# Five written-out queues, a bank table and the transfer order replaced at once in a two-layer cross-attention kernel

## Chip, cores and metric

One Trainium2 chip, all 8 of its cores. Each core computes 2 of the 16 batch entries by itself; the cores don't talk to one another. The metric is the device time of the slowest core, in microseconds (us).

## The reference

Two layers run one after the other on 16 entries of 128 rows x 512. `x` are the latents, `ctx` the context.

```python
# layer 0 (16 heads of 32)
h = concat([ctx, x], axis=1)                      # 256 rows
q = x @ q_w + q_b ; k, v = split(h @ kv_w + kv_b)
a = softmax(where(mask, q @ k.T / 32, -inf)) @ v
o = rmsnorm(a @ out_w + out_b + x) * w
y = gelu(o @ w1 + b1) @ w2 + b2 + x               # w1: 512 x 2048
# layer 1 (32 query heads, 8 key heads of 16)
q = y @ Wq + bq ; k = ctx @ Wk + bk ; v = ctx @ Wv + bv
a = softmax(q @ k.T / 4 + add_mask) @ v
out = layernorm(a @ Wo + bo + y) * gamma + beta
```

## The kernel before

All products are made in three passes (`PASSES`): every fp32 operand is split in a high part, rounded to TensorE's fp32r format, and a rest (value minus high part); high x high, high x rest and rest x high are added up in PSUM.

**Weights** come in 34 numbered units of up to 512 KB. SP loads a unit into one of 4 `raw` buffers (`load`, line 336; a load waits until the rest of the unit four back is made). POOL rounds its high part into a ring of 6 slots (`rounded_by_pool`, line 279, which also waits in `wait_slot` until the slot's last reader is through), and the DVE subtracts it for the rest (`rest_of_unit`, line 290). The semaphore `split` counts the rests, so they are made in the order of the units. The units in order: 4 for the queries and 4 for the keys of layer 0 (each with a quarter of the transposed inputs), 2 for V, 2 for O, 1 for layer 1's V (V1), 16 for the MLP (even ones w1, odd ones w2, a pair for two of the 16 column chunks `f`), then 1 for layer 1's K (K1), 2 for its Q and 2 for its O.

**Attention** is cut in pieces `n`: 0 to 3 are layer 0, 4 to 7 layer 1 (entry `n // 2 % 2`, half `n % 2` of the heads), each with four PSUM banks `j`. A piece goes through: `scores` (PE, line 882 inside), `mask` (DVE: adds the mask, negates, takes the row minimum, line 601), `exp` (ACT, line 480, with row sums), `probs` (PE transposes, line 897), `copy_probs` (ACT line 488 or DVE line 617), `reciprocal` (DVE), `widen` (POOL, line 385: spreads the reciprocals), `inverse` (PE transposes, line 904, then ACT copies, line 495), `attend` (PE, line 924 or 931), `attended` (DVE multiplies, line 626; POOL splits in high part and rest, lines 395 and 397; the DVE does it for some). `output` (line 957) multiplies by O's unit; an entry takes two calls, one for each half, after `residual` (line 945) has put the residual in the bank. `an_hi` and `aT_ready` count the split pieces.

**Between the attentions**: `square` (ACT) and `root` (POOL) make the RMS factor, `rms_scaled` (DVE) the normed rows, `turn` (PE, line 980) and `turned`/`turned_rest` their transposes nT. `value1` and `key1` are layer 1's V and K from the context and need nothing of layer 0. The MLP is `up(f)` (line 315 or, for f = 0, line 973), `gelu(f)` (ACT, line 511), `middle(f)` (DVE: high part and rest, lines 700 and 702), `down(f)` (line 315), with 4 buffers (`GS`) for gelu's result and 4 for its parts. Then the residual, `turn("yT")`, `query1` and pieces 4 to 7; at the end the layer norm (lines 659 to 669) for each entry, with its root on POOL.

Each engine works through a queue written out by hand and strictly in order. `FILLS` is the order in which the 8 PSUM banks are filled; from it `BEFORE` derives for each fill how often its bank must have been drained. `stay_awake` (line 935) issues matmuls whose result nobody reads: 6 before `turn("nT", 1)` and 2 before each of six half `scores` of pieces 5, 6 and 7 (`scores_awake`). In the MLP the order is `up(f + 2)`, `down(f)`. `key1` is issued in two halves, each behind one `turn("yT", e)`.

Of the kernel before, what the change touches and what calls it, by code (L numbers as in the profile page):

```python
# [22 lines left out]
ALU = mybir.AluOpType  # L23
# [5 lines left out]
P = 128  # L29
# [25 lines left out]
MLP_UNIT = V1_UNIT + 1  # L55
K1_UNIT = MLP_UNIT + FC
Q1_UNIT = K1_UNIT + 1
# [14 lines left out]
S0, PT0, PT1, G0, G1 = 0, 4, 5, 6, 7  # L72


def scores_of(n, banks=(S0, S0 + 1, S0 + 2, S0 + 3)):
    return [(("S", n, j), banks[j]) for j in range(SB)]


def probs_of(n, banks=(PT0, PT1, PT0, PT1)):
    return [(("P", n, j), banks[j]) for j in range(SB)]  # L80


def sums_of(n):
# [19 lines left out]
AWAKE = 2  # L103
WAKING = 4


EVACUATED = [("Q0", c) for c in range(KC)] + [("K0", c) for c in range(KC)]
EVACUATED += [("nT", 0), ("nT", 1), ("yT", 0), ("yT", 1), ("K1", 0), ("K1", 1)] + [("Q1", c) for c in range(KC)]


def build_program(nc):
# [12 lines left out]
    with ExitStack() as top:  # L124
# [207 lines left out]
        with nc.Block() as block:  # L332

            @block.sync
            def _(sp):
# [10 lines left out]
                for u in range(CK_UNIT):  # L346
                    load(u)
# [840 lines left out]
```

## Time and profile before

| | us |
|---|---|
| median of 3 runs | 171.76 |
| the runs | 171.67, 171.76, 173.15 |
| profiled execution, slowest core (core 3), span | 169.2 |
| the same, quickest core (core 6) | 164.5 |
| PE busy in the span | 155.0 (92%) |
| DVE busy | 120.2 (71%) |
| ACT busy | 74.4 (44%) |
| POOL busy | 60.8 (36%) |

The profiled execution's own time is not listed beside its span; the span is 2.6 us under the median of the runs, and it runs from the first to the last instruction of the core. The busy figures are sums over the whole span and mix stages with different limits. PE's figure holds matmuls at either granted clock, 1.2 or 2.4 GHz. "Idle before" in a row is the time the engine stood still just before that instruction, with what ended it.

### The profile page before, as it was taken

The numbers are of one execution on the slowest core, as the hardware profiler recorded it, in microseconds if no ns is written. First come the engines' busy times: TensorE is split into PE (matmuls) and PEld (weight loads), VectorE is DVE, ScalarE is ACT, GpSimd is POOL, SyncE is SP. The second block draws the span as 40 slices with busy tenths as digits, with TensorE's granted clock in tenths as the row PEclk, the third lists the DMA queues.
The fourth block names the chain that finished last, engine by engine and source line by source line (L and its number), as shares of the span: only waits on it lengthen the run. The fifth ranks groups of instructions, "written<-read, shape, count | busy, mean of one in ns | idle before, by whom it ended". The sixth has DMA issues, their size and how long they took to land.

```text
span 169.2 us, 3358 instructions; the slowest of 8 cores (164.5 to 169.2 us)
## 1 busy us (share of the span) xinstructions
PE 155.0 (92%) x1142; PEld 126.2 (75%) x1142; DVE 120.2 (71%) x350; ACT 74.4 (44%) x261; POOL 60.8 (36%) x74
## 2 busy tenths in 40 slices
PE   7999999978949999899999999999999698999970
PEld 5988877766736868699898989897997474766740
DVE  0577878599992538269779777865678946996773
ACT  3132352966904772122212121214436996996500
POOL 1254630492655070354522442145970000023011
PEclk9999999999975999999999999999999755999998
DMA  5986779841593032107855656640000000000011
GB/s 153 259 255 164 225 118 334 318 167 35 128 310 126 9 115 84 44 0 222 227 187 161 207 186 136 178 182 0 4 0 0 2 4 2 0 0 4 0 61 63
DMA packets 7199, 19.75 MB, mean 117 GB/s; under 512 B 784, under 2 KB 1552, under 8 KB 7184
## 3 DMA queue, kind: packets, MB, share of 16 engines
q1 hardware_dynamic: 7184, 19.55, 39.0%
q8 instruction: 9, 0.15, 0.3%
q14 instruction: 6, 0.05, 0.1%
HBM read 19.02 MB, written 0.52 MB: 116 GB/s over the span
## 4 chain that ended last, share of the span: by engine, by line
PE 61%; DVE 12%; DMA 9%; issue 8%; POOL 6%; ACT 2%; POOLq 0%; DVEq 0%; ACTq 0%
PE bank L315 30%; PE bank L897 8%; PE bank L957 7%; DVE pr L601 5%; DMA raw<-pieces 5%; DMA raw<-units 3%; PE bank L931 3%; PE bank L882 3%; PE bank L924 2%; PE bank L945 2%; PE bank L973 2%; PE bank L939 2%; POOL x_rows_sb L425 1%; PE bank L980 1%; POOL ring5hi L283 1%
## 5 line engine op out<-in xcount | busy, mean ns | idle before, releaser
L480 ACT ACTIVATE pr<-pr,nmax 128x128 f32<-128x128 f32 (+1 forms) x96 | 40.5, 426 | 7.8 <-DVE nmax L601 7.8
L601 DVE CUSTOM_DVE_ANT_0 pr<-bank,madd 128x128 f32<-128x128 f32 (+1 forms) x96 | 25.2, 329 | 0.3 <-PE bank L882 0.3
L511 ACT ACTIVATE pr<-bank,columns_sb 128x256 f32<-128x256 f32 x16 | 7.6, 476 | 34.1 <-PE bank L315 32.3
L617 DVE COPY pT<-bank 128x512 f32<-128x512 f32 x22 | 14.4, 685 | 11.5 <-PE bank L897 11.4
L897 PEld LDWEIGHTS bank<-columns_sb,pr 128*128 128x128 f32 x128 | 15.5, 152 | 8.0 <-issue 5.3
L897 PE MATMUL bank<-columns_sb,pr 128*128 128x128 f32 x128 | 19.5, 299 | 1.6 <-DVE nmax L601 1.3
L480 ACT ACTIVATION_READ_ACCUMULATOR pr<-pr,nmax 128x1 f32 x96 | 18.2, 190 | 0.0
L385 POOL TENSOR_SCALAR wide<-rec 128x256 f32<-128x256 f32 x8 | 4.2, 528 | 26.8 <-DVE rec L611 26.8
L283 POOL TENSOR_SCALAR ring0hi<-raw 128x1024 fp32r<-128x1024 f32 (+1 forms) x6 | 5.5, 913 | 21.3 <-DMA raw<-units 9.2
L299 DVE TENSOR_TENSOR ring0lo<-raw,ring0hi 128x1024 fp32r<-128x1024 f32 (+1 forms) x6 | 7.5, 1244 | 4.1 <-POOL ring0hi L283 4.1
L283 POOL TENSOR_SCALAR ring4hi<-raw 128x1024 fp32r<-128x1024 f32 x5 | 5.5, 1090 | 12.4 <-PE bank L315 11.0
L295 DVE TENSOR_TENSOR hTlo<-raw,hThi 128x256 fp32r<-128x256 f32 x8 | 4.4, 548 | 7.3 <-ACT hThi L288 7.2
L299 DVE TENSOR_TENSOR ring4lo<-raw,ring4hi 128x1024 fp32r<-128x1024 f32 x4 | 6.5, 1635 | 2.9 <-POOL ring4hi L283 2.9
L288 ACT ACTIVATE hThi<-raw 128x256 fp32r<-128x256 f32 x8 | 3.3, 418 | 11.4 <-DMA raw<-pieces 11.4
L283 POOL TENSOR_SCALAR ring3hi<-raw 128x1024 fp32r<-128x1024 f32 (+1 forms) x6 | 6.7, 1117 | 4.6 <-DMA raw<-pieces 2.4
L283 POOL TENSOR_SCALAR ring2hi<-raw 128x512 fp32r<-128x512 f32 (+1 forms) x6 | 5.2, 869 | 8.5 <-PE bank L315 7.8
L601 DVE DVE_READ_ACCUMULATOR2_ANT nmax<- 128x1 f32 x96 | 7.9, 82 | 0.0
L488 ACT ACTIVATE pT<-bank 128x512 f32<-128x512 f32 x10 | 5.5, 590 | 4.6 <-PE bank L897 4.6
L495 ACT ACTIVATE inv<-bank 128x256 f32<-128x256 f32 x8 | 3.0, 378 | 9.6 <-PE bank L904 9.6
L702 DVE TENSOR_TENSOR KTlo<-pr,KThi 128x256 fp32r<-128x256 f32 x16 | 6.8, 425 | 0.6
L403 POOL TENSOR_SCALAR stat<-stat 128x1 f32<-128x1 f32 x4 | 0.8, 190 | 17.2 <-ACT nrm L504 12.1
L283 POOL TENSOR_SCALAR ring1hi<-raw 128x512 fp32r<-128x512 f32 (+1 forms) x6 | 5.9, 988 | 2.8 <-DMA raw<-pieces 2.6
(219 smaller groups left out, 464.9 us busy)
## 6 DMA issues: line engine op xcount, KB each, us to landing
raw<-units SPq DMA_DIRECT2D x24, 512.0 KB, 4.3
raw<-pieces SPq DMA_DIRECT2D x8, 384.0 KB, 4.9
x_rows_sb<-x_rows SPq DMA_DIRECT2D x1, 512.0 KB, 10.7
bo_all<-rows SPq DMA_DIRECT2D x2, 256.0 KB, 8.3
raw<-units SPq DMA_DIRECT2D x2, 256.0 KB, 6.4
out<-nrm SPq DMA_DIRECT2D x2, 256.0 KB, 2.0
bv_all<-rows SPq DMA_DIRECT2D x1, 256.0 KB, 11.1
w_all<-rows SPq DMA_DIRECT2D x1, 256.0 KB, 12.9
```

Of the source, the lines that this page charges most:

```text
L283: nc.gpsimd.tensor_scalar(weights_of(u)[0], raw_of(u), unit_scale(u), 0.0, ALU.mult, ALU.add).then_inc(pool_hi, 1)
L299: nc.vector.tensor_tensor(lo, raw_of(u), hi.bitcast(F32), ALU.subtract).then_inc(split, 1)
L315: mm = nc.tensor.matmul(to, stationary(a, k), moving(b, k), start=first and k == ks[0] and (a, b) == PASSES[0], stop=last and k == ks[-1] ...
L480: last = nc.scalar.activation(part, part, ACT.Exp, bias=nmax[t][:, j * blocks + i:j * blocks + i + 1], scale=-1.0, accum_out=den[t][:, at: ...
L488: nc.scalar.activation(pT[n % 2][:, j, :], bank(("P", n, j))[:, :], ACT.Copy)\
L511: nc.scalar.activation(g[f % GS], bank(("up", f))[:, 0:N], ACT.Gelu_apprx_tanh, bias=column(B1 + f))\
L601: last = nc.vector.tensor_tensor_reduce(pr[t][:, j, cols], bank(("S", n, j))[:, cols], madd[:, e, :], -scale, FAR, ALU.add, ALU.min, nmax[ ...
L617: nc.vector.tensor_copy(pT[n % 2][:, j, :], bank(("P", n, j))[:, :]).then_inc(emptied(("P", n, j)), 1)
L702: nc.vector.tensor_tensor(gs[f % GS][1], g[f % GS], gs[f % GS][0].bitcast(F32), ALU.subtract)\
L882: mm = nc.tensor.matmul(bank(("S", n, j))[:, i * 256:(i + 1) * 256], QT[qh][strip, c, rows_of(e)], keys, start=(qh, kh) == PASSES[0], stop ...
L897: mm = nc.tensor.transpose(bank(("P", n, j))[:, i * P:(i + 1) * P], pr[n % 2][:, j, i * P:(i + 1) * P], ident)
L957: mm = nc.tensor.matmul(bank((name, e))[:, :], aT[a][:, k, rows_of(e)], w[b][:, k % 2, :], start=False, stop=r == ROUNDS - 1 and (a, b) == ...
```

## The change

It rewrites the order of all five queues, the bank table and the order of loads. Nothing in the arithmetic changes. In particular:

- **Units**: K1's unit moves from behind the MLP's to before them (the MLP's ring slots shift by one).
- **Loads (SP)**: O's two units are loaded right after `bv0`, ahead of `x_rows`, `bo0` and `w0`; K1 is loaded after V1. `w0` gets a semaphore of its own.
- **POOL**: `residual_mlp` (x_rows + b2) moves ahead of `rounded_by_pool(MLP_UNIT)`; `widen(1)` to `widen(3)` move ahead of the `attended` before them; MLP+2 and MLP+3 are rounded between `root(0, 0)` and `root(1, 1)`; each O1 unit is rounded and its rest made in turn.
- **ACT**: three of the four query evacuations of layer 0 stand between the roundings of its key units; `copy_probs` and `inverse` are mixed with the exponentials; `key1_halves` comes after `gelu(1)`; query 3's evacuation of layer 1 after `exp(4, 0)`.
- **DVE**: both O rests stand among the masks of piece 0, those of V1 and K1 after the masks of piece 1; more `copy_probs` on the DVE; MLP rests in groups.
- **PE**: all `stay_awake` matmuls go; `scores` always does four banks; V products in the order (1,1), (0,1), (1,0), (0,0); `value1`, both `turn("nT")` and the whole of `key1` follow the last layer-0 `output`; the MLP goes in bursts; `scores(4)` comes after three of the four layer-1 queries.
- **Waits**: `exp(n, j)` waits for `rec_ready` at each j, `attended(n)` for the rest of the piece before, `resid1` is awaited by entry, ring slots of O by a new `o_used`.

```diff
-MLP_UNIT = V1_UNIT + 1
-K1_UNIT = MLP_UNIT + FC
+K1_UNIT = V1_UNIT + 1
+MLP_UNIT = K1_UNIT + 1
...
-FILLS = [(("Q0", 0), G0), ... built from scores_of, probs_of, sums_of
+FILLS = [ ... 124 pairs written out, first free bank by the new order of PE
...
@@ sync
                 row("bv0", value_bias_loaded)
+                load(O_UNIT)
+                load(O_UNIT + 1)
                 sp.dma_start(x_rows[:, :, :], x_in).then_inc(resid_loaded, 16)
                 row("bo0", resid_loaded)
-                row("w0", resid_loaded)
-                for u in (O_UNIT, O_UNIT + 1):
-                    load(u)
+                row("w0", scale_loaded)
...
                 load(V1_UNIT)
+                load(K1_UNIT)
                 row("b2", mlp_bias_loaded)
@@ gpsimd, after rounded_by_pool of the key units
+                guards()
+                rounded_by_pool(V_UNIT)
+                rounded_by_pool(V_UNIT + 1)
+                rounded_by_pool(O_UNIT)
+                rounded_by_pool(O_UNIT + 1)
+                residual0()
                 rounded_by_pool(V1_UNIT)
+                rounded_by_pool(K1_UNIT)
+                widen(0)
+                residual_mlp()
                 rounded_by_pool(MLP_UNIT)
+                widen(1)
+                rounded_by_pool(MLP_UNIT + 1)
                 attended(0)
+                widen(2)
+                attended(1)
+                widen(3)
+                attended(2)
                 root(0, 0)
                 rounded_by_pool(MLP_UNIT + 2)
+                rounded_by_pool(MLP_UNIT + 3)
                 root(1, 1)
@@ scalar, layer 0
+                exp(0, 0) ... exp(0, 3), exp(1, 0), exp(1, 1), exp(1, 2)
+                copy_probs(0, 1)
+                exp(1, 3)
+                copy_probs(0, 3), copy_probs(0, 2), inverse(0)
+                copy_probs(1, 0), inverse(1), copy_probs(1, 2), copy_probs(1, 3)
+                exp(2, 0) ... exp(2, 3), exp(3, 0), exp(3, 1), exp(3, 2)
+                inverse(2), copy_probs(3, 0), exp(3, 3)
+                load_gelu(), inverse(3), square(0), square(1)
@@ vector, layer 0
+                value(1, 1)
+                rest_of_unit(O_UNIT)
+                mask(0, 0), mask(0, 1)
+                rest_of_unit(O_UNIT + 1)
+                value(0, 1), mask(0, 2), mask(0, 3)
+                mask(1, 0), mask(1, 1), mask(1, 2), reciprocal(0), mask(1, 3)
+                rest_of_unit(V1_UNIT), rest_of_unit(K1_UNIT)
+                copy_probs(0, 0), value(1, 0), value(0, 0), reciprocal(1)
+                mask(2, 0) ... mask(2, 3), copy_probs(1, 1), attended(0)
+                rest_of_unit(MLP_UNIT), mask(3, 0), mask(3, 1)
+                copy_probs(2, 1), copy_probs(2, 0), reciprocal(2), mask(3, 2), mask(3, 3)
...
+                attended(3), attended_hi(3), attended_lo(3), rms_scaled(0)
+                rest_of_unit(MLP_UNIT + 2), rest_of_unit(MLP_UNIT + 3)
+                rms_scaled(1), value1(), turned_rest nT 0, nT 1
+                rest_of_unit(MLP_UNIT + 4), rest_of_unit(MLP_UNIT + 5)
@@ vector, MLP (middle_hi and middle_lo of one f shown as middle)
+                middle(6), rests of MLP + 8, 9, 10, 11, middle(7), middle(8), rest of MLP + 12
@@ tensor, layer 0
+                value(1, 1), scores(0), value(0, 1), scores(1), probs(0, 0)
+                value(1, 0), probs(0, 1), probs(0, 2), probs(0, 3), value(0, 0), scores(2)
+                inverse(0), probs(1, 0), probs(1, 1), inverse(1), probs(1, 2), probs(1, 3)
+                attend(0), scores(3), attend(1), probs(2, 0), probs(2, 1)
+                residual("OP", 0), output("OP", 0, O_UNIT, 0, 0)
+                probs(2, 2), inverse(2), probs(2, 3), probs(3, 0), probs(3, 1), probs(3, 2)
+                residual("OP", 1), attend(2), probs(3, 3), inverse(3)
+                output("OP", 0, O_UNIT, 1, 1), attend(3)
+                output("OP", 1, O_UNIT, 0, 2), output("OP", 1, O_UNIT, 1, 3)
-                turn("nT", 0, nrm) ... stay_awake(("nT", 1), 6)
+                value1(0), value1(1)
+                turn("nT", 0, nrm, ("OP", 0)), turn("nT", 1, nrm, ("OP", 1))
+                key1()
@@ tensor, MLP
+                up(0), up(1), up(2), down(0, [0]), up(3), up(4), up(5), up(6)
+                down(0, [1]), down(1) ... down(5), down(6, [0])
+                up(7) ... up(13)
+                down(6, [1]), down(7) ... down(13)
+                up(14), up(15), down(14), down(15, [1]), down(15, [0])
@@ tensor, layer 1
-                key1(e) behind each turn("yT", e)
+                turn("yT", 0), turn("yT", 1)
+                query1(0), query1(1), query1(2), scores(4), query1(3)
+                residual("OP1", 0), residual("OP1", 1)
+                probs(4, 0), scores(5), probs(4, 1), probs(4, 2), probs(4, 3), inverse(4)
+                probs(5, 0), scores(6), attend(4), probs(5, 1), probs(5, 2), scores(7)
+                output("OP1", 0, O1_UNIT, 0, 4), inverse(5), probs(5, 3) ...
```

In the parts of the diff above several calls of the new queues stand on one line; in the kernel each has its own.

## Rows read from the trace of the kernel before

**Rows 1.** spans and mean granted clock, cores 3 and 6

```profile
core 3: 169.2 us, clock 0.945
...
core 6: 164.5 us, clock 0.988
```

**Rows 2.** chain of waits, 45 to 49 us: start us, us, what

```profile
45.21 2.33 POOL x_rows_sb L425
...
47.53 1.35 POOL wide L385
```

**Rows 3.** ACT timeline, core 3, 49 to 54 us: start us, us, instruction

```profile
49.66 0.38 ACT L495 ACTIVATE inv<-bank 128x256 f32<-128x256 f32 x1 [3.29 <-PE bank L904]
...
53.98 0.50 ACT L480 ACTIVATE pr<-pr,nmax 128x256 f32<-128x256 f32 x1
```

**Rows 4.** DVE timeline, core 3, 27 to 49 us: start us, us, instruction

```profile
27.93 0.42 DVE L601 CUSTOM_DVE_ANT_0 pr<-bank,madd 128x256 f32<-128x256 f32 x1 [0.28 <-PE bank L882]
...
32.80 1.22 DVE L299 TENSOR_TENSOR ring0lo<-raw,ring0hi 128x1024 fp32r<-128x1024 f32 x1 [2.02 <-POOL ring0hi L283]
...
34.65 0.37 DVE L601 CUSTOM_DVE_ANT_0 pr<-bank,madd 128x256 f32<-128x256 f32 x1
...
46.52 2.10 DVE L299 TENSOR_TENSOR ring3lo<-raw,ring3hi 128x1024 fp32r<-128x1024 f32 x1
```

**Rows 5.** DMA issues: KB each, us from issue to landing

```profile
raw<-units SPq DMA_DIRECT2D x24, 512.0 KB, 4.3
...
x_rows_sb<-x_rows SPq DMA_DIRECT2D x1, 512.0 KB, 10.7
```

**Rows 6.** SP timeline, core 3: start us, us, transfer

```profile
16.17 0.54 SPq L356 DMA_DIRECT2D x_rows_sb<-x_rows  x1
```

**Rows 7.** chain of waits, 62 to 73 us

```profile
62.28 1.12 PE bank L897 x8
...
63.40 1.41 PE bank L957 x6
...
65.02 1.01 PE bank L924 x32
...
73.33 1.67 PE bank L973 x12
```

**Rows 8.** PE timeline, core 3 (first line) and core 6 (second)

```profile
69.81 1.58 PE L939 MATMUL bank<-hThi 128*128 128x512 f32 x6
...
70.85 0.72 PE L973 MATMUL bank<-QThi,ring3hi 128*128 128x256 f32 x4 [0.16 <-ACT QThi L458]
```

**Rows 9.** chain of waits, 75 to 127 us

```profile
75.00 43.61 PE bank L315 x276
...
120.97 1.67 PE bank L973 x12
...
122.64 4.33 PE bank L315 x36
```

**Rows 10.** ACT timeline, layer 1's exponentials, first and last, cores 3 and 6

```profile
129.04 0.40 ACT L480 ACTIVATE pr<-pr,nmax 128x128 f32<-128x128 f32 x1 [1.57 <-DVE nmax L601]
...
157.01 0.39 ACT L480 ACTIVATE pr<-pr,nmax 128x128 f32<-128x128 f32 x1
...
126.62 0.40 ACT L480 ACTIVATE pr<-pr,nmax 128x128 f32<-128x128 f32 x1 [1.56 <-DVE nmax L601]
...
152.35 0.39 ACT L480 ACTIVATE pr<-pr,nmax 128x128 f32<-128x128 f32 x1
```

**Rows 11.** windows, 126 to 157 us, cores 3 and 6, busy us (count), PEclk

```profile
126.00:157.00 31.00, 29.13 (x234) 20.33 (x233) 23.51 (x147) 25.79 (x131) 3.48 (x7) 0.83 0.01 2
...
126.00:157.00 31.00, 28.63 (x239) 20.11 (x239) 26.24 (x153) 27.13 (x134) 4.63 (x10) 0.94 0.01 2
```

**Rows 12.** chain of waits, 139 to 164 us

```profile
139.99 1.06 PE bank L897 x4
...
160.99 3.04 PE bank L957 x12
```

More of the change, by code:

```diff
@@ L1089, in _ @@
-                for c in range(KC):
-                    query1(c)
-                scores(4, (0, 1))
-                scores(4, (2, 3))
-                scores_awake(5, (0, 1))
-                scores_awake(5, (2, 3))
-                probs_of_banks(4, (0, 1))
-                scores_awake(6, (0, 1))
+                probs(0, 0)
+                value(1, 0)
+                probs(0, 1)
+                probs(0, 2)
+                probs(0, 3)
+                value(0, 0)
+                scores(2)
@@ new lines, in _ @@
+                inverse(0)
+                probs(1, 0)
+                probs(1, 1)
+                inverse(1)
+                probs(1, 2)
+                probs(1, 3)
+                attend(0)
+                scores(3)
+                attend(1)
+                probs(2, 0)
+                probs(2, 1)
+                residual("OP", 0, resid0)
+                output("OP", 0, O_UNIT, 0, 0)
+                probs(2, 2)
+                inverse(2)
+                probs(2, 3)
+                probs(3, 0)
@@ new lines, in _ @@
+                probs(3, 1)
+                probs(3, 2)
+                residual("OP", 1, resid0)
+                attend(2)
+                probs(3, 3)
+                inverse(3)
+                output("OP", 0, O_UNIT, 1, 1)
+                attend(3)
+                output("OP", 1, O_UNIT, 0, 2)
+                output("OP", 1, O_UNIT, 1, 3)
+                value1(0)
+                value1(1)
+                turn("nT", 0, nrm, ("OP", 0))
+                turn("nT", 1, nrm, ("OP", 1))
@@ L1105, in _ @@
+                probs(5, 0)
+                scores(6)
+                attend(4)
+                probs(5, 1)
+                probs(5, 2)
+                scores(7)
+                output("OP1", 0, O1_UNIT, 0, 4)
                 inverse(5)
-                residual("OP1", 0, resid1)
+                probs(5, 3)
+                probs(6, 0)
+                probs(6, 1)
                 attend(5)
-                probs_of_banks(6, (0, 1))
-                residual("OP1", 1, resid1)
-                probs_of_banks(6, (2, 3))
@@ L1111, in _ @@
-                output("OP1", 0, O1_UNIT, 0, 4)
-                sums(6)
-                probs_of_banks(7, range(SB))
-                output("OP1", 0, O1_UNIT, 1, 5)
-                sums(7)
+                probs(6, 2)
+                probs(6, 3)
+                output("OP1", 0, O1_UNIT, 1, 5)
+                attend(6)
+                probs(7, 0)
+                probs(7, 1)
+                inverse(6)
+                probs(7, 2)
+                probs(7, 3)
+                inverse(7)
```

681 lines of the change are left out of this document (422 added, 259 removed), and 21 rows, old and new, of the table FILLS.

## The prediction

> **What bounds the kernel now.** The spans come first: the slowest core takes 169.2 us at a mean granted clock of 0.945, the quickest 164.5 at 0.988 [rows 1]. The median of the runs is 171.76, so 2.6 us lie around the profiled span of 169.2; my sum is made on core 3's span and 2.6 is added. Then I read the chain of waits in order of time, and the timelines of the engines it names. They give three stages with different limits.
>
> Stage 1, layer 0's attention, ends when the MLP's first matmul starts, at 73.3 us on core 3 and 70.85 on core 6 [rows 7, 8]. No engine is full; the queues wait for one another. O's weights hold the DVE idle for 2.02 us before its masks of piece 1 [rows 4]. Later the chain runs through POOL: the residual for the MLP (2.33 us), then widen(1) (1.35) [rows 2]. ACT's inverse(1) waits 3.29 us for that, and ACT is in order, so exp(3) starts at 53.98 and, eight instructions of 0.49 on, ends near 57.9 [rows 3], although piece 3's masks began about 48.6, as soon as the DVE's rest of an MLP unit was through [rows 4].
>
> Stage 2, the MLP, is solid matmul: 276 in 43.61 us [rows 9], and only fewer matmuls or an earlier start could help it.
>
> Stage 3, layer 1's attention, is bound by ACT's exponentials where the clock is high: 64 in 25.7 us on core 6 (126.62 to 152.35), window clock 0.94; the same ones take 28.0 us on core 3 (129.04 to 157.01), clock 0.83 [rows 10, 11]. So 2.3 us are the price of the lower TensorE clock there: four transposes take 1.06 us at 1.2 GHz [rows 12], against 1.12 for eight at 2.4 GHz [rows 7].
>
> **Stage 1 changed.** I walk the five new queues from the end of the key projection (23.6 us), which loses nothing that shows: the query evacuations now stand between the loads' roundings, and the roundings stay ahead of their matmuls.
>
> O's load is issued where x_rows' was, behind bv0. x_rows took 10.7 us to land [rows 5] from its issue at 16.17 [rows 6], so O lands near 27.5; now its rest runs at 32.80 [rows 4]. But its rest (1.22 us) and that of O+1 are now ahead of masks of piece 0. Masks 0 then run 29.7 to 34.3 instead of starting at 27.93, masks 1 34.3 to 37.1 instead of starting at 34.65 [rows 4]; exp(1) ends near 40, as now. Here nothing is gained. The load of K1 (256 KB), its rounding on POOL (some 0.6) and rest on the DVE (0.6) lie in this stretch too; the DVE is where they cost, and the walk has them.
>
> From 40.1 ACT has five copies and two inverses (3.4 us), exp(2) 4.0, exp(3) 4.0, one inverse and one copy 1.0: end of exp(3) at 52.5 against 57.9. The stall behind inverse(1) goes, because POOL now does the MLP's residual before piece 1's reciprocals exist, and widen(1) before attended(0). After exp(3) PE still has probs(3,3) 0.5, inverse 0.2, attend 1.0, three half-outputs at 1.4 [rows 7] = 5.9 us, and 0.9 for the DVE's last split: last output at 59.3.
>
> Behind it: both value products of layer 1 (2.7), two turns (0.9) and the moved key1 product, twelve matmuls as wide as one query column, 4.33 / 3 = 1.4 us [rows 9]; up(0) 5.1 us after the last output. Root(1) on POOL now waits behind the rounding of MLP+3, and rms_scaled(1) behind its rest on the DVE, 1 to 2 us late; those products cover it, and without that cover it would cost its full 2 us. The six dummy matmuls here (1.58 us [rows 8]) filled a wait; removing them gives nothing by itself. So up(0) at 64.4 with no handover time. I add 25 handovers, estimated at 0.06, = 1.5, and 1.6 for time at the lower clock, two thirds of the 2.5 us by which core 3 is behind core 6 at up(0) [rows 7, 8]: 67.5. **Term: 67.5 - 73.3 = -5.8.** Bounds: -9 (no additions), +1 (each engine's later queue entries late as now). I take the value near the walk, since durations in it are all rows of this trace.
>
> **Stage 2 changed.** The MLP issues the same matmuls, in bursts: four ups, twelve half-downs, seven ups, then downs. Four g buffers and six ring slots allow this. Closest is up(12): its unit's load can only be issued after the rest of MLP+8, and lands 4.3 us later [rows 5]; walked, its rest is done 0.85 us before PE comes to it. I put 0.5 us for stalls. At the end the two turns of y are no longer filled by key1's halves: from the last down to query 0 now 2.4 us (118.6 to 120.97), of which key1 fills 1.4; then residual 0.6 twice, turn 0.45, evacuation 0.6 and handovers, 2.8 us. **Term: 0.5 + 0.4 = +0.9.** Bounds 0 and +4. What key1 gave up here was already counted in stage 1.
>
> **Stage 3 changed.** Scores(4) comes after three query products instead of four (and k1 is long split), so the first exponential starts 6.6 us after query 0 instead of 129.04 - 120.97 = 8.07 [rows 9, 10]: -1.45. ACT's evacuation of query 3 falls inside the exponentials: +0.4. Twelve dummy matmuls go, and the split scores become whole; both free PE, not ACT. I keep core 3's 28.0 us less 0.25 for one inverse moved behind. New waits, exp(n,j) on rec for every j and attended on aT, are met before they are reached. Term -1.3. After the last exponential PE now has one probs, attend and two half-outputs (OP1's first row block is finished before; 3.04 us are those two [rows 12]); ACT's three entries before attend(7) are 1.3. Last matmul 5.5 us after instead of 164.0 - 157.4 = 6.6: -1.0 (rounded). The layer norm behind, 5.2 us, stays. **Terms: -2.3.** Bounds -5 (clock loss gone) and +5 (below).
>
> **Sum**: -5.8 + 0.9 - 2.3 = -7.2; span 162.0, time **164.6**.
>
> **Rivals.**
>
> *The DVE gives stage 1's gain back.* A rest is 1.22 us when POOL is quiet and 2.10 when POOL rounds the next unit [rows 4]. The new order puts more rests back to back with roundings. If five of the six before the MLP cost 0.88 more, 4.4 us are lost: 164.6 + 4.4 = 169.0. For: the DVE is nearly full from 30 us on in my walk. Against: of the two rests in rows 4 only one is slow. The Trainium skill (SBUF — State Buffer, "The single rule") says that the port pair which DVE and GpSimd share is an exclusive lock, so that the second one fully waits. The slow row agrees, and by that rule alone this rival's time would be the forecast. Chance 0.20.
>
> *The clock stays low: slower than before.* Dummy matmuls are gone, and after scores(4) PE has about half of 6 us idle waiting for exponentials, so it will fall to 1.2 GHz as it does on every core before. Core 3 loses 2.3 us in stage 3 at 0.83 [rows 11]. Wherever PE is the bound, each us at 1.2 GHz costs 0.5. Say stage 1 spends 14 us at that level: +7.0, of which 1.6 are in the forecast, so +5.4. Say stage 3 spends all of its attention there: PE's work from 8 us after query 0 on is 21.4 us at 2.4 GHz (16 probs 0.5, three scores 0.9, four inverses 0.22, four attends 1.0, four half-outputs 1.45), and 1.9 times that (1.06 against 0.56) at 1.2 GHz, 40.7, so the last matmul comes 48.7 us after query 0; the forecast has 6.6 + 0.4 + 27.75 + 5.5 = 40.3: +8.4. Together 178.4. It decides from some 15 us more at the low level, where 7.2 are eaten: from there on the kernel is slower. For: dropped dummies. Against: PE is denser in stage 1 than now, and the same dummies do not keep core 3's clock up. The Trainium skill (TensorE: Matmul & The Clock Gate, Part 1) says that TensorE's own recent activity sets which of the two levels is granted; rows 11 agree only in that the level falls in the stage where PE waits most. Chance 0.14.
>
> *The MLP's bursts starve.* If rests 8 to 11 in a row each take 2.10, their four times 0.88 arrive at up(12): +3.5, 168.1. Chance 0.10.
>
> *Nothing arrives*: the waits for O's weights ahead of the first masks are longer (O not landing before 31), eating 4 us, and the rest is lost at key1's new place; 171.8. Chance 0.06.
>
> **How the numbers follow.** The forecast itself has 0.50; its own range is 161.5 to 167.5. A difference of 1% (1.7 us) is about the least that measurement can tell. Rivals 1 and 3 are faster too, less 0.04 that ends within 1%: faster 0.76, same 0.10, slower 0.14. Range 159.5 to 171.5: low end by -9 in stage 1 and part of the clock gain in stage 3, high end over rivals 1, 3 and most of the fourth; the clock rival is left out.
>
> **What would show it.** Right: up(0) near 67.5; no wait of ACT over 2 us behind inverse(1); exp(3) ending before 54; the MLP solid within 1 us; first layer-1 exponential 6.6 us after query 0, last matmul 5.5 us after the last exponential. Wrong: rests at 2.1 us in a row before the MLP (rival 1); mean clock under 0.85 and more than 20 us at 0.5 (rival 2); PE idle before up(12) (rival 3); the DVE waiting for O's rest beyond 31 us (rival 4). A DMA order whose loads land later than 27.5 and 29 moves all of stage 1 with it.

## The result, and the profile after

The changed kernel takes **180.05 us** (median of 5 runs, 178.68 to 188.17), against 171.76 for the kernel before in the same session: a ratio of 1.057, with a 95% interval of 1.050 to 1.063. It is slower; 164.6 was predicted, and 171.5 was the end of the range. Times are medians of all runs, while the ratios are of the fast runs alone, those in which no group of cores ran longer at a lower granted clock. Each set of runs has its own runs of the kernel before, so where times of two sets are put side by side the text says so.

The spans of the cores come first (core, span, mean granted clock):

```profile
core 2: 169.3 us, clock 0.984
core 3: 176.6 us, clock 0.969
```

Core 3's span is 7.4 us above that of [rows 1], at a higher clock (0.969 against 0.945). So on this core the time is not lost to the clock.

The stages of the prediction have two borders, both read from TensorE's timeline: the MLP's first matmul, up(0), and the first matmul of layer 1's query 0. In the profiled run of each kernel, over its eight cores (median, in brackets least and most), in us:

| kernel | up(0) at | up(0) to query 0 | query 0 to the end |
|---|---|---|---|
| before | 71.1 (70.5 to 73.3) | 47.7 (47.6 to 47.7) | 48.2 (45.9 to 49.8) |
| changed | 70.5 (67.6 to 75.6) | 57.5 (56.8 to 59.5) | 44.3 (43.5 to 46.4) |

On core 3 alone: stage 1 +2.3 (75.64 against 73.33), stage 2 +9.8 (57.45 against 47.64), stage 3 -4.7; the sum is +7.4, the difference of the spans. Three things are to be read: stage 1 gained nothing in the median and its cores spread over 8 us; the MLP alone lost more than the whole kernel did; stage 3 gained more than predicted.

**The MLP.** The windows of core 3 (start:end and length, then busy us and count of PE, PEld, DVE, ACT and POOL, granted clock, DMA share, GB/s):

```profile
76.00:133.00 57.00, 48.20 (x296) 41.38 (x294) 42.76 (x52) 11.09 (x22) 26.83 (x19) 0.99 0.34 111
85.00:95.00 10.00, 9.65 (x51) 7.82 (x49) 6.51 (x8) 0.95 (x2) 4.92 (x4) 1.00 0.06 11
95.00:105.00 10.00, 9.26 (x73) 8.91 (x74) 8.37 (x11) 2.38 (x5) 3.27 (x2) 1.00 0.74 257
115.00:125.00 10.00, 6.12 (x36) 5.09 (x36) 9.29 (x9) 2.18 (x3) 6.62 (x5) 1.00 0.36 117
```

TensorE is busy 48.20 of 57.00 us: 8.8 us idle, where the MLP of [rows 9] ran solid. The clock is full. The DMAs stand nearly still for ten us (share 0.06) and then run at 0.74, and near the end it is the DVE that is full (9.29 of 10). Three of the waits of core 3 between 76 and 133 us, two of TensorE and one of the DVE (engine, line, waited for: us in all, times, longest):

```profile
PE bank L318 <- DVE KTlo L831: 6.5, 5, 2.5
...
DVE ring3lo L302 <- POOL ring3hi L286: 2.1, 2, 1.2
...
PE bank L318 <- DVE ring4lo L302: 0.7, 1, 0.7
```

Line 831 is the rest of a gelu result (`middle_lo`; g's split lies in the buffers of KT), line 827 its high part, a cast (`middle_hi`). So the MLP waits for g's split and hardly for weights. It is so on every core: 6.3 to 6.5 us for the splits, 0.4 to 0.7 for the rest of one weight unit. TensorE's own rows (start us, us, instruction, idle time before it and its releaser) have these waits where the MLP's bursts turn over and at its end:

```profile
103.80 0.39 PE L318 MATMUL bank<-QThi,ring4hi 128*128 128x256 f32 x1 [0.74 <-DVE ring4lo L302]
...
116.23 0.47 PE L318 MATMUL bank<-ring5hi,KThi 128*128 128x512 f32 x1 [1.61 <-DVE KTlo L831]
...
125.71 0.48 PE L318 MATMUL bank<-ring1hi,KThi 128*128 128x512 f32 x1 [2.46 <-DVE KTlo L831]
...
129.81 0.40 PE L318 MATMUL bank<-ring1hi,KTlo 128*128 128x512 f32 x1
131.06 1.25 PE L1172 MATMUL bank<-columns_sb,V 128*128 128x128 f32 x8 [0.85 <-DVE V L768]
```

The first is up(12), the place that the prediction had named; the 2.46 us stand behind one of the last two splits; the row of 129.81 is the last down, which ends 2.88 us ahead of query 0 (133.09). The DVE's and POOL's timelines there (start us, us, instruction, idle time before it and its releaser):

```profile
107.73 0.29 DVE L827 CAST KThi<-pr 128x256 fp32r<-128x256 f32 x1 [3.32 <-PE bank L318]
...
110.53 2.06 DVE L302 TENSOR_TENSOR ring5lo<-raw,ring5hi 128x1024 fp32r<-128x1024 f32 x1
112.51 2.06 DVE L302 TENSOR_TENSOR ring0lo<-raw,ring0hi 128x1024 fp32r<-128x1024 f32 x1
114.50 1.13 DVE L827 CAST KThi<-pr 128x256 fp32r<-128x256 f32 x1
...
122.36 2.02 DVE L827 CAST KThi<-pr 128x256 fp32r<-128x256 f32 x1 [0.65 <-ACT pr L575]
124.42 1.14 DVE L831 TENSOR_TENSOR KTlo<-pr,KThi 128x256 fp32r<-128x256 f32 x1
125.48 2.46 DVE L827 CAST KThi<-pr 128x256 fp32r<-128x256 f32 x1
```

```profile
109.18 1.15 POOL L286 TENSOR_SCALAR ring5hi<-raw 128x1024 fp32r<-128x1024 f32 x1 [7.84 <-PE bank L318]
110.29 1.22 POOL L286 TENSOR_SCALAR ring0hi<-raw 128x1024 fp32r<-128x1024 f32 x1
...
121.87 2.37 POOL L312 TENSOR_TENSOR ring4lo<-raw,ring4hi 128x1024 fp32r<-128x1024 f32 x1 [1.22 <-DVE ring3lo L304]
124.21 1.08 POOL L286 TENSOR_SCALAR ring5hi<-raw 128x1024 fp32r<-128x1024 f32 x1
125.38 2.42 POOL L312 TENSOR_TENSOR ring5lo<-raw,ring5hi 128x1024 fp32r<-128x1024 f32 x1
```

One and the same cast takes 0.29 us beside a quiet POOL, 1.13 beside a rounding, and 2.02 and 2.46 beside POOL's rest of an O1 unit (line 312). The other thing to see is the idle time: while TensorE runs a burst of ups, POOL has no free ring slot for 7.84 us and the DVE has nothing for 3.32; then TensorE releases slots one after another, POOL rounds unit behind unit, and the DVE's rests run at 2.06 and not 1.22.

**Stage 1** of core 3, DVE, POOL and ACT (its last layer-0 exponential):

```profile
26.68 0.29 DVE L836 TENSOR_SCALAR madd<-key_mask_sb 128x256 f32<-128x256 int32 x1 [2.58 <-DMA key_mask_sb<-key_mask]
...
32.21 1.23 DVE L302 TENSOR_TENSOR ring0lo<-raw,ring0hi 128x1024 fp32r<-128x1024 f32 x1 [1.71 <-POOL ring0hi L286]
33.36 0.41 DVE L719 CUSTOM_DVE_ANT_0 pr<-bank,madd 128x256 f32<-128x256 f32 x1
...
34.73 3.39 DVE L302 TENSOR_TENSOR ring1lo<-raw,ring1hi 128x1024 fp32r<-128x1024 f32 x1
...
42.84 2.81 DVE L302 TENSOR_TENSOR ring2lo<-raw,ring2hi 128x512 fp32r<-128x512 f32 x1
...
31.13 1.05 POOL L286 TENSOR_SCALAR ring0hi<-raw 128x1024 fp32r<-128x1024 f32 x1 [8.29 <-DMA raw<-units]
...
34.69 2.35 POOL L443 TENSOR_TENSOR resid<-x_rows_sb,bo_all 128x1024 f32<-128x1024 f32 x1 [0.35 <-DMA bo_all<-rows]
...
42.73 2.37 POOL L449 TENSOR_TENSOR x_rows_sb<-x_rows_sb,b_all 128x1024 f32<-128x1024 f32 x1
...
59.81 0.49 ACT L544 ACTIVATE pr<-pr,nmax 128x256 f32<-128x256 f32 x1
```

O's first unit has landed when POOL begins with it, at 31.13. The masks, which in [rows 4] began at 27.93, stand behind its rest and begin at 33.36. V's evacuation ahead of that rest ends at 30.50, so the wait and the rest are 2.9 us of the delay; the other 2.6 lie ahead of it, where the DVE waits 2.58 us for `key_mask`, a wait that the kernel before does not have. O's second rest then takes 3.39 us beside POOL's residual, and the rest of V1, half the width, 2.81 beside the other residual. And from the last output, which ends at 67.91, to up(0) are 7.7 us (TensorE, core 3):

```profile
72.75 0.66 PE L1172 MATMUL bank<-columns_sb,nrm 128*128 128x128 f32 x4 [1.75 <-DVE nrm L780]
...
75.64 1.05 PE L1164 MATMUL bank<-QThi,ring4hi 128*128 128x256 f32 x4
```

The second turn of nT waits 1.75 us for the scaled rows, and the key product stands between it and up(0). It takes 2.48 us here, from 73.16 to 75.64, at a granted clock of 0.55:

```profile
73.20:75.60 2.40, 2.40 (x14) 2.40 (x13) 2.14 (x4) 0.60 (x1) 0.00 (x0) 0.55 0.54 201
```

On the four cores whose clock stays full there (2, 5, 6 and 7) it takes 1.51 to 1.52 us, on the other four 2.41 to 2.71.

**Stage 3** (ACT, layer 1's first and last exponential, core 3):

```profile
139.73 0.40 ACT L544 ACTIVATE pr<-pr,nmax 128x128 f32<-128x128 f32 x1 [1.59 <-DVE nmax L719]
...
165.32 0.39 ACT L544 ACTIVATE pr<-pr,nmax 128x128 f32<-128x128 f32 x1
```

Query 0 starts at 133.09, so the first exponential comes 6.64 us behind it (8.07 before; 6.64 to 6.66 on six cores, 9.1 and 9.2 on cores 7 and 1), and the 64 take 26.0 us, against 28.4 from the first to the end of the last in [rows 10].

### The profile page after: what moved, and what is told of

The parts are those of the page before. It is cut to its first block, busy times and chain, and to the rows that moved or that the text cites. A ratio compares the mean times of both kernels' runs of the same rounds, so it can differ in the third digit from the quotient of the medians.

```text
span 176.6 us, 3354 instructions; the slowest of 8 cores (169.3 to 176.6 us)
## 1 busy us (share of the span) xinstructions
PE 146.4 (83%) x1124; PEld 118.1 (67%) x1124; DVE 131.5 (74%) x351; ACT 73.6 (42%) x260; POOL 67.1 (38%) x74
## 4 chain that ended last, share of the span: by engine, by line
PE 37%; DVE 20%; issue 12%; ACT 11%; DMA 11%; POOL 5%; POOLq 0%; DVEq 0%; ACTq 0%
PE bank L318 19%; ACT pr L544 9%; DMA raw<-units 6%; DMA raw<-pieces 5%; PE bank L1146 5%; DVE KThi L827 4%; PE bank L1092 4%; DVE pr L719 3%; DVE ring1lo L302 2%; PE bank L1119 2%; PE bank L1164 2%; DVE KTlo L831 2%; DVE ring5lo L302 2%; PE bank L1082 2%; DVE ring0lo L302 2%
## 5 line engine op out<-in xcount | busy, mean ns | idle before, releaser
L719 DVE CUSTOM_DVE_ANT_0 pr<-bank,madd 128x128 f32<-128x128 f32 (+1 forms) x96 | 25.3, 326 | 1.0 <-PE bank L1082 1.0
L1092 PE MATMUL bank<-columns_sb,pr 128*128 128x128 f32 x128 | 18.2, 278 | 3.5 <-ACT pr L544 3.5
L1092 PEld LDWEIGHTS bank<-columns_sb,pr 128*128 128x128 f32 x128 | 14.0, 141 | 7.8 <-ACT pr L544 5.7
L827 DVE CAST KThi<-pr 128x256 fp32r<-128x256 f32 x16 | 11.6, 726 | 9.0 <-PE bank L318 8.1
L286 POOL TENSOR_SCALAR ring5hi<-raw 128x1024 fp32r<-128x1024 f32 x5 | 5.5, 1098 | 18.1 <-PE bank L318 16.6
L831 DVE TENSOR_TENSOR KTlo<-pr,KThi 128x256 fp32r<-128x256 f32 x16 | 9.7, 604 | 0.5
L302 DVE TENSOR_TENSOR ring1lo<-raw,ring1hi 128x1024 fp32r<-128x1024 f32 (+1 forms) x6 | 9.2, 1542 | 0.9 <-POOL ring1hi L286 0.9
L286 POOL TENSOR_SCALAR ring3hi<-raw 128x512 fp32r<-128x512 f32 (+1 forms) x6 | 6.5, 1088 | 8.3 <-PE bank L318 3.1
L286 POOL TENSOR_SCALAR ring1hi<-raw 128x1024 fp32r<-128x1024 f32 (+1 forms) x6 | 8.0, 1339 | 4.0 <-DMA raw<-pieces 2.5
L421 POOL TENSOR_SCALAR aThi<-an 128x256 fp32r<-128x256 f32 x5 | 2.9, 587 | 15.4 <-DVE an L744 15.4
L286 POOL TENSOR_SCALAR ring2hi<-raw 128x512 fp32r<-128x512 f32 (+1 forms) x6 | 7.7, 1289 | 0.7 <-DMA raw<-pieces 0.7
L318 PE MATMUL bank<-ring1hi,KThi 128*128 128x512 f32 x12 | 4.9, 409 | 3.7 <-DVE KTlo L831 3.7
```

Of the source, the lines that this page charges most:

```text
L286: nc.gpsimd.tensor_scalar(weights_of(u)[0], raw_of(u), unit_scale(u), 0.0, ALU.mult, ALU.add).then_inc(pool_hi, 1)
L302: nc.vector.tensor_tensor(lo, raw_of(u), hi.bitcast(F32), ALU.subtract).then_inc(split, 1)
L318: mm = nc.tensor.matmul(to, stationary(a, k), moving(b, k), start=first and k == ks[0] and (a, b) == PASSES[0], stop=last and k == ks[-1] ...
L719: last = nc.vector.tensor_tensor_reduce(pr[t][:, j, cols], bank(("S", n, j))[:, cols], madd[:, e, :], -scale, FAR, ALU.add, ALU.min, nmax[ ...
L827: nc.vector.tensor_copy(gs[f % GS][0], g[f % GS]).then_inc(g_hi, 1)
L831: nc.vector.tensor_tensor(gs[f % GS][1], g[f % GS], gs[f % GS][0].bitcast(F32), ALU.subtract)\
```

## The experiments

All but e4 start from the changed kernel. The columns are those of the table above.

| kernel | time | ratio to before (95%) | up(0) at | to query 0 | to the end |
|---|---|---|---|---|---|
| e1 | 169.62 | 1.007 (0.997 to 1.017) | 73.5 (69.1 to 74.4) | 47.6 | 44.0 |
| e2 | 175.51 | 1.026 (1.014 to 1.038) | 71.0 (66.5 to 74.1) | 53.9 | 44.2 |
| e3 | 176.78 | 1.039 (1.027 to 1.051) | 68.1 (66.9 to 70.3) | 57.6 | 45.2 |
| e4 | 171.06 | 1.003 (0.998 to 1.008) | 69.8 (67.5 to 73.4) | 48.1 | 46.7 |
| e5 | 180.06 | 1.058 (1.038 to 1.078) | 69.4 (67.6 to 72.2) | 57.5 | 44.3 |
| e6 | 166.39 | 0.974 (0.965 to 0.983) | 68.8 (66.9 to 71.8) | 47.6 | 44.2 |
| e7 | 165.39 | 0.968 (0.958 to 0.978) | 69.1 (67.3 to 70.3) | 47.5 | 45.4 |
| e8 | 173.56 | 1.016 (1.007 to 1.024) | 72.1 (66.4 to 74.9) | 52.4 | 44.6 |
| e9 | 162.36 | 0.951 (0.947 to 0.955) | 65.8 (65.2 to 69.0) | 47.7 | 44.1 |
| e10 | 165.66 | 0.966 (0.962 to 0.971) | 69.0 (67.3 to 71.0) | 47.5 | 44.2 |
| e11 | 162.73 | 0.969 (0.957 to 0.981) | 65.5 (64.7 to 68.1) | 47.7 | 44.0 |

e1 to e4 are one set, e5 to e8 one, e9 and e10 one, and e11 and the changed kernel each their own. The profiled run is one run each, and stage 1 differs between runs of one order: changed, e1, e2 and e8 have the same stage 1 and medians from 70.5 to 73.5. Stage 2 does not have that scatter.

**e1: the MLP as before.**

```diff
-up(0), up(1), up(2), down(0, [0]), up(3) ... up(6), down(0, [1]) ... (bursts)
+for f in range(LAG): up(f)
+for f in range(FC - 2): up(f + LAG) if there is one; down(f)
...
-DVE: rests of MLP + 8, 9, 10, 11 in a row
+DVE: one rest behind each middle(f)
-POOL: rounded(O1), rest(O1), rounded(O1 + 1), rest(O1 + 1)
+POOL: rounded(O1), rounded(O1 + 1), rest(O1), rest(O1 + 1)
```

> The changed kernel with the MLP stage in the order of before: up(f + 2), down(f) on PE, one middle and one rest in turn on the DVE, and on POOL both O1 roundings first, then both O1 rests. Stage 1 and stage 3 stay changed. Measured so far, from the MLP's first matmul to query 0, median of the cores: before 47.7 us, changed 57.5. Theory A (the bursts and the grouped rests starve the DVE): the stage falls back to 47.5 to 49.5 and the kernel takes 170 to 172 us, 9 less than changed. Rival B (key1's new place and the shifted ring slots cost it): the stage stays above 54, the kernel above 176. Rival C (the low clock without the dummy matmuls costs it): stage 2 is at the full clock already, so C too expects no fall.

The stage is back at 47.5 to 47.7 us on every core, 9.9 less in the median. The time is 10.4 us under the changed kernel's 180.05, which is of another set; by the two ratios (1.007 and 1.057) it is 5%, or 8.4 us. Stages 1 and 3, which stay changed, together are worth nothing that can be told: the interval of the ratio is 0.997 to 1.017. It also shows something not looked for: the MLP takes the same 47.6 us without the key product between the turns as the kernel before with it.

**e2: the bursts stay, POOL's O1 rests wait until the last g is split.**

```diff
 rounded_by_pool(O1_UNIT)
-rest_by_pool(O1_UNIT)
 rounded_by_pool(O1_UNIT + 1)
+pool.wait_ge(g_split, FC)
+rest_by_pool(O1_UNIT)
 rest_by_pool(O1_UNIT + 1)
```

> The changed kernel, but POOL makes the two O1 rests (2.4 us each) only after the DVE has finished the last middle of the MLP (g_split 16). In the changed trace the casts of chunks 14 and 15 take 2.02 and 2.46 us instead of 0.29 beside them. Theory A2 (POOL's two-input operations block the DVE's copies): the last two casts go back to 0.3, stage 2 loses 3 to 4 us (57.5 to about 54), the kernel 176 to 177.5. Rival (the casts are late because of their inputs): no change, 179 to 181. If O1's rests then come too late for the first O1 output, stage 3 grows instead; they have over 15 us.

From 57.5 to 53.9 us: 3.6 of the 9.9 were the two casts that stood behind POOL's rests. The other 6.3 are what e1 undoes besides: the bursts, the DVE's rests in groups and the order of the last half-downs. These three were not tested one by one. The last can be read: from the end of the last down to query 0 e2 takes 2.9 us and e1 2.3, on all cores, so 0.6 lies there.

**e8: the other half, the MLP's order of before with POOL's O1 order as changed** (e1 without its POOL lines).

> The changed kernel with the MLP's order of before on TensorE and the DVE, but POOL's queue as changed: each of output projection 1's two units has its rest taken right behind its rounding. It splits e1 into its two parts. Theory A (POOL's two-input rests of 2.4 us block the DVE's casts whatever the order of the matmuls): up(0) to query 0 takes 47.6 + 3.6 = 51.2 us, the 3.6 being what e2 gained; time 173.2. Theory B (they only hurt where the bursts have left the DVE in arrears): 47.6 to 48.6 us, time 170 to 171.

52.4 us, 4.8 over e1, and all of it in the last two splits. DVE and POOL of core 3:

```profile
114.91 0.28 DVE L827 CAST KThi<-pr 128x256 fp32r<-128x256 f32 x1
115.23 2.58 DVE L831 TENSOR_TENSOR KTlo<-pr,KThi 128x256 fp32r<-128x256 f32 x1
117.73 1.13 DVE L827 CAST KThi<-pr 128x256 fp32r<-128x256 f32 x1
118.90 2.52 DVE L831 TENSOR_TENSOR KTlo<-pr,KThi 128x256 fp32r<-128x256 f32 x1
...
115.14 2.39 POOL L312 TENSOR_TENSOR ring4lo<-raw,ring4hi 128x1024 fp32r<-128x1024 f32 x1 [1.22 <-DVE ring3lo L304]
...
118.80 2.34 POOL L312 TENSOR_TENSOR ring5lo<-raw,ring5hi 128x1024 fp32r<-128x1024 f32 x1
```

Against e1, where POOL makes the same two rests when the last split is done:

```profile
115.24 0.29 DVE L827 CAST KThi<-pr 128x256 fp32r<-128x256 f32 x1 [0.82 <-ACT pr L575]
115.57 0.43 DVE L831 TENSOR_TENSOR KTlo<-pr,KThi 128x256 fp32r<-128x256 f32 x1
...
117.27 2.38 POOL L312 TENSOR_TENSOR ring4lo<-raw,ring4hi 128x1024 fp32r<-128x1024 f32 x1
...
119.80 2.37 POOL L312 TENSOR_TENSOR ring5lo<-raw,ring5hi 128x1024 fp32r<-128x1024 f32 x1
```

POOL starts 0.09 us ahead of the DVE in the one case (115.14 against 115.23) and the DVE's 0.43 becomes 2.58: it waits until POOL is through and then runs. Theory A stands: no arrears from bursts are needed. The new order with its bursts costs 6.3 by itself (e2) and POOL's order 4.8 (e8); both together cost 9.9, so 1.2 overlap.

**e3: O's rests behind the masks.**

```diff
-rest_of_unit(O_UNIT), mask(0, 0), mask(0, 1), rest_of_unit(O_UNIT + 1), value(0, 1), mask(0, 2), mask(0, 3)
+mask(0, 0) ... mask(0, 3), rest_of_unit(O_UNIT), value(0, 1)
 mask(1, 0) ... reciprocal(0), mask(1, 3)
+rest_of_unit(O_UNIT + 1)
```

> The changed kernel with the rests of O's two units on the DVE put behind the masks of piece 0 and of piece 1 (as before roughly), everything else as changed. In the changed trace mask(0, 0) starts at 33.4 us on core 3 because the DVE waits for the rest of O (its weights land at 31.1) and the rest of O+1 takes 3.39 us between masks. Theory A3: mask(0, 0) starts near 29 to 30.5, up(0) comes 2 to 4 us earlier (median of cores 70.5 now), kernel 176 to 178. Rival (masks are not what stage 1 waits for): up(0) within 1 us of now, kernel 179 to 181.

up(0) comes at 68.1 and not at 70.5 in the median, at 70.3 and not at 75.6 on the last core; the ratio falls from 1.057 to 1.039, some 3 us, between two sets and with intervals that touch. The same edit made on e1 (e6, below, again two sets) brings it from 1.007 to 0.974. The reason for the spread is that a core's O weights land anywhere between 24 and 32 us, in one and the same run. For the eight cores of the changed kernel POOL begins to round the first unit of O at 28.3, 26.6, 24.3, 31.1, 32.2, 25.3, 27.4 and 29.9, and up(0) follows at 72.3, 69.7, 67.6, 75.6, 74.5, 70.3, 68.2 and 70.8: late where O is late (correlation 0.85). The load was issued at 16.9 to 18.2 us on all of them, so the spread arises in the transfer. In e1, e2 and e8, whose stage 1 is the same, the correlation is 0.76 to 0.88. With the rests behind the masks O starts over much the same spread, and the correlation has no fixed sign: 0.62 in e3, 0.88 in e6, 0.11 in e7, -0.94 in e10. What is seen each time is that the cores lie closer together: up(0) spreads over 3.0 to 4.9 us, and over 5.3 to 8.5 in the four kernels with the changed stage 1 (e5, with early rests and earlier loads, has 4.7 and a correlation of 0.38). The metric is that of the slowest core, so an early wait costs what the latest of eight transfers costs.

**e4: the kernel before without its 18 dummy matmuls.**

```diff
-stay_awake(("nT", 1), 6)
-stay_awake(("S", n, banks[0]), AWAKE)
```

> The kernel before without its 18 dummy matmuls, nothing else. Clock theory (rival 2 of the prediction): stage 3 of before (query 0 to the end, 45.9 to 49.8 us by core) grows by 2 us or more and more time is at 1.2 GHz: kernel 174 to 177. Theory A (dummies do little): stage 3 gets 0 to 1.5 us shorter, since they stood in PE's queue, kernel 170 to 172.

No difference in the time that can be measured. But the dummies do two things that the time does not show. In the ten runs of e4 no core has a mean clock above 0.967, and the median is 0.946; in the runs of the kernel before in the same set the median is 0.977 and the highest 0.999. So they keep the clock up on some cores, though not on the slowest, which sets the time. And where the clock is low all the same, they cost time. The windows from the first to the last exponential of layer 1, core 3 of the kernel before and core 0 of e4:

```profile
129.04:157.40 28.36, 26.49 (x203) 18.32 (x202) 21.75 (x138) 25.68 (x131) 3.48 (x7) 0.82 0.01 2
...
125.56:152.38 26.82, 22.02 (x179) 15.52 (x174) 21.61 (x138) 25.58 (x131) 3.48 (x7) 0.81 0.01 2
```

At nearly the same clock the exponentials take 1.5 us less without the dummies. It is so throughout: the kernel before takes 26.0 to 26.1 us at 0.93 (three cores), 28.4 at 0.82 (three) and 29.8 to 29.9 at 0.77 (two); e4 takes 26.8 to 26.9 at 0.81 (six) and 27.9 at 0.76 (two), and has no core at 0.93. In this one profile e4's stage 2 is 0.4 us longer and its stage 3 is 1.5 shorter in the median.

**e5: the key units' roundings and rests ahead of the four query evacuations of layer 0**, on ACT and the DVE.

```diff
-rounded_by_act(CK_UNIT), query 0, query 1, query 2, rounded_by_act(CK_UNIT + 1), query 3, ...
+rounded_by_act(CK_UNIT) ... rounded_by_act(CK_UNIT + 3), query 0 ... query 3
```

> The changed kernel, but the four key and context units are rounded and their rests taken one after the other, ahead of all four evacuations of query 0, on ACT and on the DVE. Theory (the evacuations between the roundings hold back the loads that wait for those units): key_mask is issued near 14.7 us instead of 16.74 on core 3, the first scores product comes 1 to 2 us earlier than 28.61, up(0) 1 to 2 us earlier; time 178.5, about 1.5 less than the changed kernel. Rival (the query evacuations become the late ones, and O's load is late anyway): the load is issued earlier but up(0) stays within 0.5 us of the changed kernel's; time 180.

The first half came: key_mask is issued at 14.65 and not at 16.74 on core 3. The second can't be told: the seven runs lie anywhere between 176.7 and 182.1 us, the interval is 4% wide, and up(0) is 1.1 earlier in the one profile, which is within what stage 1 differs between runs.

**e6: e1 and e3 together; e7: e6 and e5 together; e10: e7 again.**

> The changed kernel with the MLP's and the DVE's order of before (e1) and with O's rests behind the masks (e3). Theory (the two losses lie in different stages and add): up(0) at 67 to 70 us as in e3, 47.6 us from up(0) to query 0 as in e1, 43.5 to 46 from there on; e1's 169.6 less 2.4 to 3.3 gives 166.8, a ratio of 0.976 against before. Rival (the earlier start of the MLP finds its weights not there, because the loads set the pace): up(0) early but over 48.5 us to query 0, time within 0.5 of 169.6.

> e6 and e5 together. Theory: where e5's earlier loads are worth 1 us in stage 1, they are worth it here too: 1 us less than e6, 165.8, a ratio of 0.970. Rival (with O's rests out of the way the masks' mask matrix is not what stage 1 waits for): same as e6 within 0.5 us, 166.8.

> e7 once more, beside e9 on one chip, for the comparison of the two. Expected as measured: 165.4 us, a ratio of 0.968 against before.

e6 is 166.39, where 166.8 was expected: the two losses lie in different stages and add. By its ratio it is 2.6% faster than the kernel before, or 4.4 us. e7 is another 1.0 faster, with intervals that overlap, so e5's part stays unproven.

**e9: layer 1's key projection back behind the MLP**, the rest as e7.

```diff
-K1_UNIT = V1_UNIT + 1
-MLP_UNIT = K1_UNIT + 1
+MLP_UNIT = V1_UNIT + 1
+K1_UNIT = MLP_UNIT + FC
...
 turn("nT", 1, nrm, ("OP", 1))
-key1()
...
 turn("yT", 0, y, ("A", 0))
+key1(0)
 turn("yT", 1, y, ("A", 1))
+key1(1)
```

> e7 with layer 1's key projection where the kernel before has it: its unit loaded behind the MLP's, rounded and split there, its halves between the two turns of y, its evacuation behind them. Theory (the product is 1.4 us of TensorE ahead of the MLP, and at its old place it only fills waits, since in e1, e6 and e7 up(0) to query 0 takes the same 47.6 us without it as before with it): up(0) 1.4 us earlier than e7's, or some 67.6 in the median of the cores, up(0) to query 0 47.7 us, and time 1.4 less than e7, 164.0. Rival A (the product ahead of the MLP is itself hidden behind the wait for nT's rest): up(0) as in e7, time within 0.4 of e7. Rival B (evacuation and halves of k1 at the old place delay query 0's evacuations or scores(4)): up(0) 1.4 earlier, given back between query 0 and the first exponential; time as e7 or more.

> e9 with the weights of layer 1's key projection laid out in memory behind the MLP's too, where its unit number reads them (in e9 it read a neighbour's). The instructions and their order are e9's. Expected as e9: 162.4 us within 0.5, a ratio of 0.951; up(0) at 65 to 69 us, 47.7 us from there to query 0, 8.07 - 1.4 = 6.7 us from query 0 to the first exponential. If the data mattered to the time, it would show here; no theory has it so.

In e9 the weights in memory still lay in the changed kernel's order, so each unit of the MLP and K1 read the one stored ahead of its own; e11 has them in their places. The two times, 162.36 and 162.73, agree, and e11 computes all of the reference. Against e10, in the same set, e9 is some 3 us faster (ratios 0.951 and 0.966, medians 162.4 and 165.7), more than the 1.4 expected. From up(0) to query 0 both take the same (47.7 and 47.5). From the last layer-0 output to up(0) e11 takes 4.95 us on every core and e10 6.77 to 7.98. So 1.8 us of it lie there, on the cores where the key product takes its 1.5 us, and more where the clock is low. The rest lies ahead of that; the nearest row for it is the DVE's rest of K1 in e7, with POOL's residual beside it, priced in the prediction at 0.6 (core 3):

```profile
36.53 2.90 DVE L302 TENSOR_TENSOR ring3lo<-raw,ring3hi 128x512 fp32r<-128x512 f32 x1
...
36.04 2.83 POOL L449 TENSOR_TENSOR x_rows_sb<-x_rows_sb,b_all 128x1024 f32<-128x1024 f32 x1
```

In e11 that residual is there still (2.39 us) and holds up another rest, that of O's second unit, for 3.36 us in all, so how much of the gain is this one was not separated.

**The faster version.** e11 takes 162.73 us, a ratio of 0.969 (0.957 to 0.981); the same order in e9's set has 0.951 (0.947 to 0.955). So it is 3 to 5% faster than the kernel before. It keeps the changed kernel's bank table but for the MLP's and the key product's banks, stage 3 and POOL's early residual, and undoes the MLP's order, the order of POOL's O1 rests, O's rests ahead of the masks, the query evacuations among the roundings, and the move of the key projection.

## Why the prediction was wrong, step by step

**Stage 2, +0.9 predicted, +9.8 measured, is the step that failed.** The term looked at one wait only, that of up(12) for its weights, and put "0.5 us for stalls" on it. That wait came at its size: up(12) stood 0.74 us on core 3 (0.4 to 0.7 on the others). What TensorE waited for was something the term did not contain, the split of gelu's result, 6.5 us in five waits, 3.7 of it at the last two splits. The walk took the DVE's instructions at their quiet durations; while POOL catches up with its roundings after a burst, rests at 2.06 us and casts at 1.13 stand ahead of the splits that the downs need. With the DVE's groups and the last half-downs this is 6.3 us (e2 against e1). The bound of +4 was given without a working, and rival 3's +3.5 counted slow weight rests and no split. The other part had no term at all: the move of POOL's first O1 rest ahead of the second O1 rounding stands in the list of changes, and was costed at nothing without a reason. It costs 4.8 us by itself (e8), because it lands on the two last splits, for which TensorE has nothing else to do. "0.4 at the end" came, 2.88 us from the last down to query 0 against 2.36, but not for the reason given: e1 has no key halves there either and takes 2.3. It goes with the order of the last half-downs, which e1 puts back: in the changed kernel both entries end together, and the turns wait for both.

**Stage 1, -5.8 predicted, -0.6 in the median and +2.3 on core 3.**
- "O lands near 27.5" is the middle of what the cores do (24.3 to 32.2) and on the core that sets the time it was 31.1. The transfer times of [rows 5] are medians of one core and say nothing of that spread. The fourth rival named the mechanism ("O not landing before 31") and gave it 0.06.
- "Here nothing is gained" for O's rests ahead of the masks should have been a loss: 2.4 us of up(0) in the median and some 3 us of time (e3).
- "Loses nothing that shows", said of the query evacuations, missed a queue: V+1's load waits for a key unit's rest, which now stands behind the evacuations, and key_mask and all behind it went out 2.1 us later on core 3 (16.74 against 14.67). What it costs in the end stays open (e5).
- The rests of O, V1 and K1 were priced at 1.22 and 0.6. They took 3.39, 2.81 and, in e7, 2.90, beside POOL's residuals, which the same walk had moved there.
- exp(3) ended at 60.3 on core 3 and not at 52.5; on the best core, core 2, at 53.2. The stall at inverse(1) did go, as said, but ACT now waits 2.14 us ahead of inverse(0), which had no term; in [rows 3] it was 3.29 at inverse(1).
- "Output to up(0) 5.1 us" was 6.8 to 8.2 us. That TensorE "fills" a wait with the key product was the wrong reading: where it stood before it cost nothing (e1, e9), and here it costs its full length and pushes up(0). The 1.4 us put on it hold at the full clock (1.5); behind the wait of 1.75 us half of the cores run it at the lower level, for 2.4 to 2.7 us. So the move costs 1.5 us or more in stage 1 and gains nothing in stage 2.

**Stage 3, -2.3 predicted, -4.7 on core 3, -4.0 in the median.** The first exponential 6.6 us after query 0: 6.64 on core 3, and 9.1 to 9.2 on two others. The last matmul 5.5 after the last exponential: 5.7 to 6.8. What was left out as a bonus came: the exponentials take 26.0 to 26.2 us on every core, at a clock of 0.93 or 1.00, where core 3 took 28.4 before at 0.82. The prediction called that difference the price of the lower clock and said that the dummies' going frees PE and not ACT. By e4 1.5 of core 3's 2.4 us go with the dummies alone, at the same low clock. The rest goes with the changed kernel's clock, which is higher there without any dummies. That its new order of layer 1 raises it is a guess; no run tests it.

**The rivals.** The first had the right mechanism and the wrong place: the DVE is slowed by POOL, but the longest delays are those of casts, splits and rests beside POOL's two-input operations, not of rests beside roundings, and most of it is lost in the MLP. The Trainium skill (SBUF — State Buffer, "Who interferes with whom") says that DVE and GpSimd share one port pair, that whoever issues first holds it for its whole instruction, and that the other one blocks fully; e8's 115.14, 115.23 and 2.58 agree with that, and so do the 2.02 and 2.46 of the casts. The prediction weighed the rule by one row, 2.10 against 1.22, and put it down to a rounding. That row began at 46.52 [rows 4], 1.3 us into POOL's residual of 2.33 us [rows 2], so by that rule it showed only the remainder of one long hold; a DVE instruction that begins just behind such an operation pays all of it, as the 3.39, 2.81 and 2.58 do. The clock rival fell: core 3's clock is higher than before, 0.969 against 0.945, and 1.00 against 0.82 over layer 1's exponentials. Its premise was half right, since e4 lowers the clock of the quick cores, but the time does not follow. The third rival had the right stage and the wrong wait: of the four rests from MLP+8 to MLP+11 all took 1.21 or 1.22 us on core 3, and one took 2.06 on each other core, and up(12) waited at most 0.74. The fourth has the slowest core's stage 1 right, its weights of O not landing before 31 us.

## What to carry to other kernels

An instruction's price depends on what the engine with which it shares something is doing at that moment: before two queues are reordered, list the long operations of POOL (here those with two inputs, 2.4 us), and put each where the DVE has nothing urgent; one that begins a tenth of a microsecond ahead of a split that TensorE waits for costs its whole length. Work of a producer chain that is spread evenly should not be bunched: bursts that look free on TensorE leave the feeders (the DVE and POOL) idle and then make them late together. And in a kernel timed by its slowest core, no early step may wait for a transfer whose landing differs by 8 us between the cores, nor is a product to be moved away from a place where it hides behind waits.

## What the runs showed of the hardware

- A DVE cast of 128x256 takes 0.29 us alone, 1.13 beside a POOL rounding of 1.05 to 1.2 us and up to 2.46 beside a POOL subtraction of 2.4; a subtraction of the same width 0.43 and up to 2.58. The masks, with one of their inputs in PSUM, kept 0.41 to 0.42 us also beside POOL's roundings.
- The same 512 KB load, issued by the same queue at 16.9 to 18.2 us, was there for POOL at 24.3 us on one core and at 32.2 on another.
- Without the 18 dummy matmuls the kernel before ran as fast (ratio 1.003). No core had a mean clock over 0.967, against up to 0.999 with them, and at a clock of 0.81 or 0.82 layer 1's exponentials took 26.8 us and not 28.4.
- A product of twelve matmuls behind a wait of 1.75 us took 1.5 us on the cores that kept the full clock and 2.4 to 2.7 on the others (0.55 on core 3).
